# Two attention stages of an eight-stage kernel: 66-row score matmuls with band operands in buffers of their own, and a state scan whose output is turned and summed on TensorE

## The chip, the cores and the metric

The kernel is one program on one core of a Trainium2 chip. The metric is device microseconds of one execution; smaller is better. Five engines work beside each other and are ordered by semaphores: TensorE (PE; its weight loads are PEld), VectorE (DVE), ScalarE (ACT), GpSimd (POOL) and SyncE (SP), which issues all DMAs here.

## The reference, cut to what matters

Eight stages run one after the other on a residual stream of 2048 tokens of 128 features. The change touches two of them. The first is attention over 16 heads of 8 features and two sequences of 1024 tokens, with a score that has two added terms that depend on the bucket of the distance between query and key:

```
rel = make_log_bucket_position(arange(q)[:, None] - arange(k)[None, :], 32, 64)
# scores = (q k^T + q . posk[bucket] + k . posq[bucket]) / sqrt(3 * 8)
# probs  = softmax(scores);  ctx = probs @ v
```

Beyond a distance of 64 the bucket is constant, so both terms depend there on the query or the key alone. Only a band around the diagonal needs its own values.

The other is a state scan (stage `attn_b`), over 2 sequences of 1024 steps, 128 features and 16 states. Per state n, with B and C projections of the input:

```
decay[t] = exp(dt[t] * A[:, n]);   inp[t] = dt[t] * x[t] * B[t, n]
h[t]     = decay[t] * h[t-1] + inp[t]
y[t]    += h[t] * C[t, n];         y = y * sigmoid(z)
```

## The kernel before, in words

**First attention (`attn_a_heads`).** There are 32 pairs of sequence and head, called heads here; each has 8 query tiles of 128 tokens. One tile is a step; s counts steps over two heads, t = s % 8 the tile in its head, n all steps (256). A step's scores are 128 x 1024. Queries and keys come from DRAM, split into bf16 parts that are stacked to 48 rows, and 9 more rows add the constant far term (57 rows). To the right of the diagonal the key operand is `km_s` (one sign of the far term), to the left `kp_s`. In the diagonal tile the two halves of the queries need different signs over 64 keys, so `base` issues two matmuls on 64 query columns there. The band's own values are worked out one head ahead: `band_tiles` multiplies `q_s` and `kp_s` (48 rows) with a table `tb_s`, ACT copies the result to `raw`, POOL turns it into `band`, SP writes `band` to DRAM and reads it back skewed (`window_trip`) as `cwin` (added by DVE) and `pwin` (added by PE as a transposed matmul in `base`).

In step n each engine has a fixed order, written out by hand:

- PE: `base(n)` (L622, L626), `times_v(n-2)` (L648), `add_parts(n-3)` (L657), `turn(n-1)` (L636, 8 transposes of the probabilities), and for t < 4 `band_tiles` (L596, L598) of the next head.
- DVE: add `cwin` (L736), row maximum (L739), `keep_out(n-2)` (L708, the product with V), `keep_turned(n-1)` (L724).
- ACT: `keep_turned(n-1)` (L762, the other half), for t < 4 `keep_band` (L768), then the exponential of step n (L783), which gives `probs_ready`.
- SP, once per head: `load_head` for the next head, as soon as the buffers of the head before are free, then `window_trip`.

`turn(n-1)` waits for `probs_ready` of n-1, `base(n)` for that of n-2, `times_v` for both halves of `keep_turned`, `band_tiles` for `out_kept` of n-2 (it writes the banks that the product with V lies in) and for its operands.

**The scan (`attn_b`).** `attn_b_prepare` normalizes, turns and projects the input and works out dt. `attn_b_scan` has N = 32 rounds k (16 states for each sequence), each on 128 x 1024: PE makes B and C of this state, repeated over all 128 partitions, by matmuls with a repeated weight column (L1594, fp32), DVE forms `inp` (L1633), scans (L1641) and multiplies with C (L1651), ACT gives `decay` (L1615), POOL adds the result to `y` (L1670). `attn_b_finish` multiplies by the gate and projects. Between stages all engines meet at a barrier.

## Time and profile before

| | us |
|---|---|
| three runs | 3325.80, 3340.72, 3362.01 |
| their median | 3340.72 |
| the profiled execution | 3328.67 |
| its span in the trace | 3326.9 |
| granted clock, mean | 0.869 |
| the heads of the first attention | 104.4 to 992 |
| the stage `attn_b` | 1515.8 to 1725.7 |

Times in the trace run from the start of the span. A matmul's end is modelled, so busy PE time says little; the distance from one start to the next says more. The granted clock of TensorE is 1.0 or 0.5 at any moment (2.4 or 1.2 GHz); a stretch that holds both has a mean between. Everything below is from the profiled execution.

### The profile page before, as it was taken

The numbers are of one execution on the slowest core, as the hardware profiler recorded it, in microseconds if no ns is written. First come the engines' busy times: TensorE is split into PE (matmuls) and PEld (weight loads), VectorE is DVE, ScalarE is ACT, GpSimd is POOL, SyncE is SP. The second block draws the span as 40 slices with busy tenths as digits, with TensorE's granted clock in tenths as the row PEclk, the third lists the DMA queues.
The fourth block names the chain that finished last, engine by engine and source line by source line (L and its number), as shares of the span: only waits on it lengthen the run. The fifth ranks groups of instructions, "written<-read, shape, count | busy, mean of one in ns | idle before, by whom it ended". The sixth has DMA issues, their size and how long they took to land. (4 is left out here: it accounts for less than half of the span.)

```text
span 3326.9 us, 63636 instructions
## 1 busy us (share of the span) xinstructions
PE 2613.7 (79%) x22422; PEld 1565.6 (47%) x22422; DVE 2124.3 (64%) x3639; ACT 1490.7 (45%) x2334; POOL 1019.5 (31%) x1347
## 2 busy tenths in 40 slices
PE   3799999999985778775857967964888888876667
PEld 1466666666663564553324734732333333334545
DVE  4476777777777756755978638646666555545454
ACT  2355555555553444433215425421444444443443
POOL 2233333333324414311967017011222222221111
PEclk7598999999997889887988978976888777778898
DMA  7344444444421101100002002014111111100000
GB/s 184 92 111 102 102 114 114 109 115 113 109 71 48 32 15 40 27 14 3 0 29 50 6 24 50 7 40 153 40 38 39 38 38 40 42 12 12 8 12 20
DMA packets 222883, 184.23 MB, mean 55 GB/s; under 512 B 39748, under 2 KB 191896, under 8 KB 220696
## 3 DMA queue, kind: packets, MB, share of 16 engines
q1 hardware_dynamic: 222744, 182.35, 21.5%
q8 instruction: 91, 1.49, 0.2%
q14 instruction: 48, 0.39, 0.0%
HBM read 103.02 MB, written 60.25 MB: 49 GB/s over the span
## 5 line engine op out<-in xcount | busy, mean ns | idle before, releaser
L2238 ACT ACTIVATE dh_probT<-dh_tt 128x1024 f32<-128x1024 f32 x288 | 291.8, 1028 | 370.7 <-PE dh_tt L2010 370.7
L739 DVE TENSOR_REDUCE ah_negmax<-ah_scores 128x1 f32<-128x1024 f32 x256 | 313.5, 1225 | 8.9
L762 ACT ACTIVATE ah_probT<-ah_turned 128x512 f32<-128x512 f32 x256 | 152.9, 597 | 358.5 <-PE ah_turned L636 358.5
L808 POOL TENSOR_TENSOR ah_far<-ah_masks,ah_raw 128x512 f32<-128x512 f32 x128 | 134.3, 1049 | 577.7 <-ACT ah_raw L768 577.3
L2171 DVE TENSOR_REDUCE dh_tile_max<-dh_sa 128x8 f32<-128x1024 f32 x192 | 234.7, 1222 | 108.4 <-PE dh_sa L1975 108.0
L636 PE MATMUL ah_turned<-ident_s,ah_prob 128*128 128x128 f32 x2048 | 287.0, 285 | 1.4 <-ACT ah_prob L783 1.4
L783 ACT ACTIVATE ah_prob<-ah_scores,ah_negmax 128x1024 f32<-128x1024 f32 x256 | 284.0, 1109 | 0.0
L736 DVE TENSOR_TENSOR ah_scores<-ah_scores,ah_cwin 128x256 f32<-128x256 f32 (+1 forms) x256 | 106.6, 416 | 260.4 <-PE ah_scores L622 138.8
L636 PEld LDWEIGHTS ah_turned<-ident_s,ah_prob 128*128 128x128 f32 x2048 | 246.0, 153 | 2.3 <-issue 2.2
L2039 PE MATMUL dh_outp<-dh_probT,dh_v 128*32 128x512 f32 (+3 forms) x1536 | 232.7, 650 | 2.6 <-ACT dh_outT L2243 2.3
L724 DVE COPY ah_probT<-ah_turned 128x512 f32<-128x512 f32 x256 | 176.8, 691 | 22.8 <-PE ah_turned L636 20.7
L2171 DVE TENSOR_REDUCE dh_tile_max<-dh_sb 128x4 f32<-128x512 f32 x192 | 132.0, 688 | 90.5 <-PE dh_sb L1975 90.5
L622 PE MATMUL ah_scores<-ah_km,ah_q 57*64 57x64 bf16 (+5 forms) x640 | 172.9, 278 | 11.4 <-DMA ah_cwin<-aa_win 11.4
L648 PE MATMUL ah_shared<-ah_probT,ah_v 128*32 128x128 f32 x4096 | 170.6, 286 | 1.5 <-DVE ah_probT L724 0.8
L1594 PE MATMUL ab_banks<-ab_xT,bs_wrep 128*128 128x512 f32 x256 | 120.2, 614 | 48.0 <-DVE bs_hc L1651 24.5
L812 POOL TENSOR_TENSOR ah_band<-ah_raw,ah_far 128x512 f32<-128x512 f32 x128 | 151.4, 1183 | 10.0
L626 PE MATMUL ah_scores<-ident_s,ah_pwin 128*128 128x128 f32 x704 | 152.2, 307 | 0.0
L1670 POOL TENSOR_TENSOR ab_y<-ab_y,bs_hc 128x1024 f32<-128x1024 f32 x32 | 134.8, 4214 | 25.1 <-DVE bs_hc L1651 24.9
L2010 PE MATMUL dh_tt<-dh_q_t,dh_k_t 51*128 51x512 bf16 (+3 forms) x768 | 133.3, 384 | 10.3 <-DMA dh_q_t<-dh_max_rows 5.0
L2283 POOL TENSOR_TENSOR dh_gate<-dh_unit 128x1 f32<-128x1 f32 x160 | 31.1, 194 | 351.8 <-ACT dh_probT L2238 351.8
L622 PE MATMUL ah_scores<-ah_kp,ah_q 57*64 57x64 bf16 (+3 forms) x576 | 138.4, 275 | 0.0
L1975 PE MATMUL dh_sb<-dh_k_s,dh_q_s 48*128 48x512 bf16 x192 | 91.2, 475 | 52.9 <-DVE dh_max_rows L2182 27.7
(481 smaller groups left out, 5926.4 us busy)
## 6 DMA issues: line engine op xcount, KB each, us to landing
aa_win<-ah_band SPq DMA_DIRECT2D x128, 256.0 KB, 3.9
ah_pwin<-aa_win SPq DMA_DIRECT2D x128, 192.0 KB, 3.4
ah_cwin<-aa_win SPq DMA_DIRECT2D x128, 192.0 KB, 3.8
ffn0a_v_prev<-ffn0a_v_own SPq DMA_DIRECT2D x14, 520.0 KB, 4.5
ffn1a_v_prev<-ffn1a_v_own SPq DMA_DIRECT2D x14, 520.0 KB, 4.8
dh_q_s<-df_qh SPq DMA_DIRECT2D x64, 96.0 KB
dh_k_s<-df_kh SPq DMA_DIRECT2D x64, 96.0 KB
dh_q_t<-df_qh SPq DMA_DIRECT2D x64, 96.0 KB, 2.4
```

What stands on the lines that cost most here:

```text
L622: mm = pe.matmul(scores[rows, s % 2, bank, c0 - b0:c1 - b0], lhs, rhs, start=j == 0, stop=j == len(todo) - 1 and not turns, skip_group_che ...
L626: mm = pe.matmul(scores[:, s % 2, bank, kt * P - b0:kt * P + P - b0], pwin[:, par, kt, (t - kt + 1) * P:(t - kt + 2) * P], ident[:], start ...
L636: mm = pe.transpose(turned[:, kt, :], prob[:, s % 2, kt * P:(kt + 1) * P], ident[:])
L648: mm = pe.matmul(outp[r:r + VCOLS, :], v_s[:, s // QT, kt, :], probT[:, s % 2, kt, :], start=kt < 4, stop=kt >= 4, tile_position=(0, r), s ...
L724: dve.tensor_copy(probT[:, s % 2, QT // 2:QT, :], turned[:, QT // 2:QT, :]).then_inc(kept_v, 1)
L739: dve.tensor_reduce(negmax[:, s % 2:s % 2 + 1], row, AX.X, ALU.max, negate=True).then_inc(max_ready, 1)
L762: act.activation(probT[:, s % 2, 0:QT // 2, :], turned[:, 0:QT // 2, :], ACT.Copy).then_inc(kept_a, 1)
L783: act.activation(prob[:, s % 2, :], scores[:, s % 2, :, :].rearrange("p b c -> p (b c)"), ACT.Exp, bias=negmax[:, s % 2:s % 2 + 1], accum_ ...
L812: pool.tensor_tensor(dst, pair_of[:, :, :, 0:P], far[:], ALU.add).then_inc(band_kept, 1)
L2039: mm = pe.matmul(outp[r:r + VCOLS, q0:512], v_s[:, par, m, kt, :], probT[:, bank, m, col:col + 512 - q0], start=step == 2 or (step == 0 an ...
L2171: dve.tensor_reduce(dst, src, AX.X, ALU.max).then_inc(s_max, 1)
L2238: act.activation(probT[:, j], tt[:, (TS * par + j) % 2], ACT.Exp).then_inc(exp_done, 1)
```

## The change

**Attention.** The far rows are stacked twice below the 48 (66 rows in all). In `q_s` the upper 9 hold the far term only for the first 64 queries of a tile, the lower 9 only for the last 64, the rest is zero. `kp_s` and `km_s` have the same sign in both. For the 64 keys of the diagonal a new operand `kx_s` has one sign above and the other below, so one matmul on all 128 queries takes the place of two on 64. The score matmuls of both halves come first, the `pwin` transposes after them. `band_tiles` reads `qb_s`, `kb_s` and `tb_s`, buffers of their own, filled to 66 rows with zeros and loaded by `load_band` one head earlier than before. A head now takes 15 DMAs for operands instead of 7. Four memsets on POOL clear the buffers first, and SP waits for them (`ops_clear`). On DVE `keep_out(n-2)` stands ahead of the row maximum.

**Scan.** C is projected with tokens on partitions (`ct`). B (16 states) is projected once, in `attn_b_prepare`, split there by DVE into three bf16 parts (`bparts`, 96 rows), and spread over the partitions by a bf16 matmul with a 0/1 operand `pick`, which POOL writes at the start. Each round PE turns `h` (8 transposes), ACT multiplies each 128 x 128 block by C as its per-partition scale while it copies it to `hcT`, and PE adds it up, turned back, in PSUM by an fp32 matmul with the identity (8 a round). DVE loses the multiplication by C, POOL the addition; DVE multiplies the sum by the gate once per sequence (`keep_y`).

```
 def base(s):  ...
+    cuts = ((0, lo, kp_s[:, par, :]), (lo, lo + 64, None), (lo + 64, SEQ, km_s[:, par, :]))
+            rhs = kx_s[:, par, t, :] if k is None else k[:, c0:c1]
+            mm = pe.matmul(scores[:, s % 2, bank, c0 - b0:c1 - b0], q_s[:, par, lo:lo + P], rhs, start=j == 0, ...)
...
 # sync
+    def load_band(g, par):
+        for dst, src in ((qb_s, qh[g]), (kb_s, kh[g]), (tb_s, tab[g])):
+            sp.dma_start(dst[0:STACK, par, :], src).then_inc(band_ops[par], 16)
     def run(i, first, last):
             g1 = 2 * i + par + 1
+            if not last:
+                load_band(g1 + 1, par)
             since(sp, window_added, QT * (g1 - 1))
             load_head(g1, 1 - par)
             window_trip(g1, 1 - par)
+    sp.wait_ge(ops_clear, 4)
+    load_band(0, 0)
+    load_band(1, 1)
...
 # vector, step n of the attention
+    if not (first and s < 2):
+        keep_out(n - 2, s)
     dve.wait_ge(window_added, n + 1)
     dve.tensor_reduce(negmax[...], row, AX.X, ALU.max, negate=True).then_inc(max_ready, 1)
-    if not (first and s < 2):
-        keep_out(n - 2, s)
...
 # gpsimd
+    pool.memset(q_s[:], 0.0).then_inc(ops_clear, 1)   # and qb_s, kb_s, tb_s
...
 # scan, PE
+    def turn(k):
+        pe.wait_ge(scanned, k + 1)
+        for half in range(2):
+            since(pe, weighed, 2 * (k - 1) + half + 1)
+            for j in range(HALF):
+                mm = pe.transpose(banks[:, 4 + half, ...], h[:, k % 2, t * P:(t + 1) * P], ident[:])
+            mm.then_inc(turned, 1)
+    def add_up(k):
+        for half in range(2):
+            pe.wait_ge(weighed, 2 * k + half + 1)
+            for j in range(HALF):
+                mm = pe.matmul(banks[:, 6 + half, ...], hcT[:, k % 2, t, :], ident[:], start=..., stop=...)
+        mm.then_inc(y_added, 1)
+    for k in range(N):   # after spread(0)
+        if k + 1 < N: spread(k + 1)
+        if k >= 1: add_up(k - 1)
+        turn(k)
 # scan, ACT
+    def weigh(k):
+        since(act, y_added, k - 1)
+        for half in range(2):
+            act.wait_ge(turned, 2 * k + half + 1)
+            for j in range(HALF):
+                mm = act.activation(hcT[:, k % 2, t, :], banks[:, 4 + half, ...], ACT.Copy, scale=ct[:, b * QT + t, n:n + 1])
+            mm.then_inc(weighed, 1)
+    for k in range(N):   # after decays(0), decays(1)
+        weigh(k)
+        if k + 2 < N: decays(k + 2)
 # scan, DVE: scan(k), feed(k + 1); weigh(k) and POOL's additions are gone
```

In the middle of a head without band tiles (t = 5), PE's order before is this. `x8` stands for eight rows alike.

```order
 L636 MATMUL ah_turned<-ident_s,ah_prob 128x128 x8
 L622 MATMUL ah_scores<-ah_kp,ah_q 128x512
 L622 MATMUL ah_scores<-ah_km,ah_q 128x192
 L622 MATMUL ah_scores<-ah_kp,ah_q 128x256
 L622 MATMUL ah_scores<-ah_km,ah_q 64x64
 L622 MATMUL ah_scores<-ah_kp,ah_q 64x64
 L626 MATMUL ah_scores<-ident_s,ah_pwin 128x128 x3
 L648 MATMUL ah_shared<-ah_probT,ah_v 32x128 x8
 L657 MATMUL ah_shared<-ah_gather,ah_outT 128x8
 L636 MATMUL ah_turned<-ident_s,ah_prob 128x128 x8
```

After the change the same step of PE reads so.

```order
 L651 MATMUL ah_turned<-ident_s,ah_prob 128x128 x8
 L636 MATMUL ah_scores<-ah_kp,ah_q 128x512
 L636 MATMUL ah_scores<-ah_kp,ah_q 128x256
 L636 MATMUL ah_scores<-ah_kx,ah_q 128x64
 L636 MATMUL ah_scores<-ah_km,ah_q 128x192
 L641 MATMUL ah_scores<-ident_s,ah_pwin 128x128 x3
 L663 MATMUL ah_shared<-ah_probT,ah_v 32x128 x8
 L672 MATMUL ah_shared<-ah_gather,ah_outT 128x8
 L651 MATMUL ah_turned<-ident_s,ah_prob 128x128 x8
```

One matmul is gone, and none before the product with V has 64 output rows any more. On DVE a steady step of the attention is, before:

```order
 L736 TENSOR_TENSOR ah_scores<-ah_scores,ah_cwin 128x256
 L739 TENSOR_REDUCE ah_negmax<-ah_scores 128x1
 L708 COPY ah_outT<-ah_shared 128x128
 L724 COPY ah_probT<-ah_turned 128x512
 L736 TENSOR_TENSOR ah_scores<-ah_scores,ah_cwin 128x256
```

And after, with the copy of the product with V in second place:

```order
 L751 TENSOR_TENSOR ah_scores<-ah_scores,ah_cwin 128x256
 L723 COPY ah_outT<-ah_shared 128x128
 L756 TENSOR_REDUCE ah_negmax<-ah_scores 128x1
 L739 COPY ah_probT<-ah_turned 128x512
 L751 TENSOR_TENSOR ah_scores<-ah_scores,ah_cwin 128x256
```

The maximum, which ACT's exponential waits for, now stands behind a copy that waits for PE's product with V. In the scan PE has only L1594 (B and C) before; after, two rounds read so:

```order
 L1653 MATMUL ab_banks<-ab_bparts,bs_pick 128x512 x2
 L1674 MATMUL ab_banks<-ident_s,bs_hcT 128x128 x8
 L1663 MATMUL ab_banks<-ident_s,bs_h 128x128 x8
 L1653 MATMUL ab_banks<-ab_bparts,bs_pick 128x512 x2
 L1674 MATMUL ab_banks<-ident_s,bs_hcT 128x128 x8
```

The transposes of round k+1 (L1663) stand behind the sums of round k (L1674), and these wait for ACT.

## Rows read from the trace of the kernel before

**Rows 1.** Windows, L783 alone (two instructions a step): ACT busy, clock, DMA.

```profile
376.40:966.70 590.30, 211.12 (x352) 1.00 0.47 111
```

**Rows 2.** Windows: length, busy us (instructions) by engine, clock, DMA share, GB/s.

```profile
104.40:992.00 887.60, 841.68 (x9052) 571.87 (x9052) 639.96 (x1084) 505.24 (x891) 281.25 (x278) 0.96 0.44 105
2350.00:2900.00 550.00, 476.09 (x3714) 170.84 (x3713) 332.36 (x434) 267.25 (x298) 156.48 (x543) 0.81 0.13 39
```

**Rows 3.** Timeline, PE, a step without band tiles: start, length, instruction.

```profile
578.45 0.22 PE L622 MATMUL ah_scores<-ah_kp,ah_q 57*128 57x128 bf16 x1
578.60 0.21 PE L622 MATMUL ah_scores<-ah_km,ah_q 57*64 57x64 bf16 x1
578.75 0.55 PE L626 MATMUL ah_scores<-ident_s,ah_pwin 128*128 128x128 f32 x3
579.22 0.65 PE L648 MATMUL ah_shared<-ah_probT,ah_v 128*32 128x128 f32 x16
...
580.04 1.07 PE L636 MATMUL ah_turned<-ident_s,ah_prob 128*128 128x128 f32 x8
581.04 0.39 PE L622 MATMUL ah_scores<-ah_kp,ah_q 57*128 57x512 bf16 x1
```

**Rows 4.** Timeline, PE, another stage: full-row fp32, then full-row bf16.

```profile
1152.38 1.06 PE L1275 MATMUL ffn0aw_projp<-ffn0a_wo,ffn0aw_oT 128*128 128x128 f32 x8
1153.28 0.59 PE L1231 MATMUL ffn0aw_scores<-ffn0aw_maskb,ffn0aw_identb 128*128 128x512 bf16 x2
```

**Rows 5.** Timeline, ACT, the same step as rows 3; in brackets idle time before.

```profile
581.15 0.60 ACT L762 ACTIVATE ah_probT<-ah_turned 128x512 f32<-128x512 f32 x1 [1.26 <-PE ah_turned L636]
581.64 1.11 ACT L783 ACTIVATE ah_prob<-ah_scores,ah_negmax 128x1024 f32<-128x1024 f32 x1
582.64 0.20 ACT L783 ACTIVATION_READ_ACCUMULATOR ah_prob<-ah_scores,ah_negmax 128x1 f32 x1
```

**Rows 6.** Timeline, ACT, a step with band tiles.

```profile
571.42 0.60 ACT L768 ACTIVATE ah_raw<-ah_shared 128x516 f32<-128x516 f32 x1 [0.17 <-PE ah_shared L598]
571.92 1.11 ACT L783 ACTIVATE ah_prob<-ah_scores,ah_negmax 128x1024 f32<-128x1024 f32 x1
```

**Rows 7.** Timeline, DVE, the same step as rows 3.

```profile
579.80 1.23 DVE L739 TENSOR_REDUCE ah_negmax<-ah_scores 128x1 f32<-128x1024 f32 x1
580.94 0.28 DVE L708 COPY ah_outT<-ah_shared 128x128 f32<-128x128 f32 x1
```

**Rows 8.** Waits, 350 to 950 us: total, times, longest.

```profile
PE ah_shared L596 <- DMA ah_tb<-aa_tab: 15.8, 22, 1.2
```

**Rows 9.** Timeline, PE, the start of the heads.

```profile
101.82 0.29 PE L596 MATMUL ah_shared<-ah_tb,ah_q 48*128 48x129 bf16 x1 [7.98 <-DMA ah_tb<-aa_tab]
```

**Rows 10.** Groups by line: shapes, count, busy us, mean ns, idle before.

```profile
L2307 POOL MEMSET dh_q_t<- 128x2048 bf16 x1 | 1.8, 1810 | 67.0 <-POOLq L56 67.0
```

**Rows 11.** Timeline, DVE, a steady round of the scan.

```profile
1597.71 2.29 DVE L1641 TENSOR_TENSOR_SCAN bs_h<-bs_decay,bs_inp 128x1024 f32<-128x1024 f32 x1
1599.91 1.26 DVE L1633 SCALAR_TENSOR_TENSOR bs_inp<-ab_banks,bs_brow,ab_dtx 128x1024 f32<-128x1024 f32 x1
...
1602.28 2.29 DVE L1641 TENSOR_TENSOR_SCAN bs_h<-bs_decay,bs_inp 128x1024 f32<-128x1024 f32 x1
```

**Rows 12.** Timeline, PE, 24 fp32 passes of 128 columns (12 matmuls).

```profile
1507.89 2.94 PE L1393 MATMUL ffn0g_banks<-ffn0g_w,ffn0g_hid 128*128 128x128 f32 x24 [0.78 <-DVE ffn_u L1450]
```

**Rows 13.** Timeline, ACT, 128-column activations with a bias column.

```profile
3064.60 0.36 ACT L2653 ACTIVATE ll_k<-ll_banks,ll_kmax 128x128 f32<-128x128 f32 x1
3064.85 0.20 ACT L2653 ACTIVATION_READ_ACCUMULATOR ll_k<-ll_banks,ll_kmax 128x1 f32 x1
```

**Rows 14.** Timeline, the scan's preparation and start.

```profile
1543.85 1.23 DVE L1554 TENSOR_SCALAR ab_dt<-ab_dt 128x2048 f32<-128x2048 f32 x1 [5.20 <-ACT ab_dt L1537]
1547.07 2.29 DVE L1556 TENSOR_TENSOR ab_dt<-ab_dt,bp_pos 128x2048 f32<-128x2048 f32 x1 [1.99 <-ACT ab_dt L1539]
1565.39 2.29 DVE L1641 TENSOR_TENSOR_SCAN bs_h<-bs_decay,bs_inp 128x1024 f32<-128x1024 f32 x1
```

More of the change, by code:

```diff
@@ L620, in base @@
-                        turns = [kt for kt in (t - 1, t, t + 1) if 0 <= kt < QT and b0 <= kt * P < b1]
-                        for j, (rows, c0, c1, lhs, rhs) in enumerate(todo):
-                            mm = pe.matmul(scores[rows, s % 2, bank, c0 - b0:c1 - b0], lhs, rhs, start=j == 0,
-                                           stop=j == len(todo) - 1 and not turns, skip_group_check=True)
-                        for kt in turns:
-                            mm = pe.matmul(scores[:, s % 2, bank, kt * P - b0:kt * P + P - b0],
-                                           pwin[:, par, kt, (t - kt + 1) * P:(t - kt + 2) * P], ident[:], start=False,
-                                           stop=kt == turns[-1], is_transpose=True, skip_group_check=True)
+                        todo = [(max(c0, b0), min(c1, b1), k) for c0, c1, k in cuts if max(c0, b0) < min(c1, b1)]
@@ new lines, in base @@
+                        closed = not any(b0 <= kt * P < b1 for kt in turns)
+                        for j, (c0, c1, k) in enumerate(todo):
+                            rhs = kx_s[:, par, t, :] if k is None else k[:, c0:c1]
+                            mm = pe.matmul(scores[:, s % 2, bank, c0 - b0:c1 - b0], q_s[:, par, lo:lo + P], rhs, start=j == 0,
+                                           stop=closed and j == len(todo) - 1, skip_group_check=True)
+                    for j, kt in enumerate(turns):
+                        bank, at = kt * P // 512, kt * P % 512
+                        last = j == len(turns) - 1 or turns[j + 1] * P // 512 != bank
+                        mm = pe.matmul(scores[:, s % 2, bank, at:at + P],
+                                       pwin[:, par, kt, (t - kt + 1) * P:(t - kt + 2) * P], ident[:], start=False,
+                                       stop=last, is_transpose=True, skip_group_check=True)
@@ L1523, in _ @@
                                   stop=True).then_inc(projected, 1)
+                pe.wait_ge(b_loaded, 64)
+                for c in range(NCH):
+                    if c >= 2:
+                        pe.wait_ge(b_kept, c - 1)
+                    pe.matmul(banks[0:BROWS, 6 + c % 2, :], wb[:], xT[:, c * 512:(c + 1) * 512], start=True,
+                              stop=True).then_inc(b_mm, 1)
+                pe.wait_ge(gate, NCH - 1)
+                for t in range(NT):
+                    mm = pe.matmul(banks[:, 0, t * NSTATE:(t + 1) * NSTATE], xT[:, t * P:(t + 1) * P], wc[:], start=True, stop=True)
+                mm.then_inc(c_mm, 1)
             @block.scalar
@@ L1588, in _, with spread @@
             def _(pe):
-                pe.wait_ge(repeated, 2)
-                def project(i, k, bank, sem):
+                def spread(k):
+                    since(pe, inp_ready, k - 1)
                     for c in range(2):
                         tok = (k // NSTATE) * SEQ + c * 512
-                        mm = pe.matmul(banks[:, bank + c, :], wrep[:, i, k % NSTATE, :], xT[:, tok:tok + 512],
+                        mm = pe.matmul(banks[:, 2 * (k % 2) + c, :], pick[:, k % NSTATE, :], bparts[:, tok:tok + 512],
@@ new lines, in add_up @@
+                def add_up(k):
+                    n = k % NSTATE
+                    if n == 0 and k:
+                        pe.wait_ge(y_kept, k // NSTATE)
+                    for half in range(2):
+                        pe.wait_ge(weighed, 2 * k + half + 1)
+                        for j in range(HALF):
+                            t = half * HALF + j
+                            mm = pe.matmul(banks[:, 6 + half, j * P:(j + 1) * P], hcT[:, k % 2, t, :], ident[:],
+                                           start=n == 0 and j == 0, stop=n == NSTATE - 1 and j == HALF - 1,
+                                           skip_group_check=True)
+                    mm.then_inc(y_added, 1)
@@ L1606, in _ @@
+                pe.wait_ge(picked, 1)
+                spread(0)
+                for k in range(N):
+                    if k + 1 < N:
+                        spread(k + 1)
+                    if k >= 1:
+                        add_up(k - 1)
+                    turn(k)
+                add_up(N - 1)
             @block.scalar
             def _(act):
-                act.wait_ge(loaded, 80)
+                act.wait_ge(loaded, 32)
                 act.activation(a[:], a[:], ACT.Exp).then_inc(a_exp, 1)
@@ L1610, in _, with decays @@
                 act.wait_ge(a_ready, 1)
-                for k in range(N):
-                    if k >= 2:
-                        act.wait_ge(scanned, k - 1)
+                def decays(k):
+                    since(act, scanned, k - 1)
                     tok = (k // NSTATE) * SEQ
```

183 lines of the change are left out of this document (106 added, 77 removed).

## The prediction

> **What bounds the kernel now.** The eight stages run one after the other, so what counts is which wait ends last inside the two stages that change. I read the windows first, then the timeline of each engine in one steady step of the attention, then the waits, and then the same for the scan.
>
> In 590.3 us at a granted clock of 1.0 the exponential of the attention has 352 instructions, two a step, so 22 heads of 8 steps, 26.8 us each [rows 1]. All heads take 888 of 3327 us [rows 2]. In a step without band tiles PE starts the transposes of one step at 580.04 and the next ones 2.95 us later. That time is PE's own: transposes 1.00, scores 1.14, product with V 0.57, sums 0.25 us, each from one start to the next [rows 3]. Part of it is no work. Eight transposes at 0.109 us would take 0.87, but the next matmul, on 57 rows, comes 1.00 after their start; from 128 output columns to 64 takes 0.15 us for 128 streamed columns (0.053 at 2.4 GHz), from 64 back to the full array 0.15 for 64 columns. So a change of the rows or columns in use costs about 0.1 us each time, and a step has four or five, of which those into and out of the product with V stay. That the rows in use and not the data type cause it is seen in another stage: 8 passes of fp32 on 128 rows are followed by a bf16 matmul on 128 rows after 0.90 us, which is 8 times 0.112, with nothing lost [rows 4].
>
> A second loop, through ACT, runs just under that. The transposes start at 580.04; ACT's copy starts at 581.15 (+1.11), the exponential 0.49 later, its accumulator is read 1.00 after that and takes 0.20 [rows 5]; then the next transposes may start, about 0.05 later. Sum 2.85 us. In a step with band tiles ACT also copies them, which puts 0.50 in front of the exponential [rows 6]: 3.35 us. DVE needs about 2.6 us a step and is in neither loop.
>
> In the scan DVE is the bound: 1602.28 less 1597.71 is 4.57 us a round, 2.20 for the scan, 1.18 for `inp`, 1.19 for the product with C [rows 11].
>
> **Attention: PE.** Without the changes of shape the step's PE time is 0.87 for the transposes, about 0.90 for the scores (1024 columns of bf16 at 2.4 GHz 0.43, three transposes 0.33, the change to the product with V 0.10 and its drain), 0.57 and 0.25: 2.6 us, so 0.35 is saved on PE, but only 0.10 on the path, where the loop through ACT takes over at 2.85. In a step with band tiles PE took 3.1 to 3.7 us; band tiles add 0.25, so PE would need 2.85 and the loop takes 3.35. Four steps of each kind make 4 x 2.85 + 4 x 3.35 = 24.8 us a head. Before, the wait for `tb_s` was paid on top: 15.8 us in 22 heads [rows 8], 0.7 each, and it goes since `load_band` runs a head ahead. I take 25.0 a head, 0.2 above the sum as an allowance for the turn from one head to the next, so 1.8 us less. For 29 heads at full clock that is **-52 us**. The ends: if only half of the 0.35 us came about and the band steps kept some wait, a head is 25.8 and the gain 29; at the bare sum it is 58.
>
> The mean clock of all heads is 0.96, so about 71 of 888 us ran at half clock [rows 2], at the start and once near 320 us. There all is PE's own; four changes at 0.1 us in some 13 steps give **-5 us**.
>
> **Attention: the moved copy on DVE.** It waits for PE's product with V, 0.57 us long plus its end, while the add of `cwin` ahead of it takes 0.43: some 0.3 us of waiting and 0.28 of copying [rows 7] now stand before the maximum. From the start S of one step's transposes the next scores are there at S + 1.8 (0.87, 0.76 of scores, a drain), and the maximum 0.8 + 0.28 + 1.17 later, at S + 4.05. ACT wants it at S + 2.85 (the next transposes) + 1.11 + 0.49 = S + 4.45. So 0.4 us of cover is left, and the cost is 0; with the cover gone it would be up to 0.6 us in each of 256 steps. What is queued behind the waiting copy is the maximum and DVE's half of the turned copy. In return `out_kept` comes 1 us earlier, ahead of the band tiles that waited for it.
>
> **Attention: DMAs and start.** A head has 15 operand DMAs instead of 7. By SP's timeline they go out at the head's start at 0.3 to 0.6 us each, some 7 us where it was 3, and the window store that comes next waits for POOL until 9 to 11 us. So the cover is 2 to 4 us, and the cost 0. If the extra traffic delayed each store by 2 us, the windows would still arrive 3 us ahead of use. At the start four memsets come first on POOL: three of 2048 bf16 at 1.81 us [rows 10] and a small one, **+5.9 us** until the first band tiles. Then PE waited 7.98 us for the second head's table, which SP loaded only after the whole first window trip [rows 9]; that load now is among the first: **-8.0 us**.
>
> **Scan: preparation.** After `pos` DVE had 5.20 us of idle time and, during ACT's logarithm, 1.99 [rows 14]. Into the first go four evictions (3.0), the C bias (0.4) and a cast (1.25). But C waits for PE: four B matmuls (0.86 each, fp32, two passes of 0.43) and 16 C matmuls of two passes that cost a weight load each, 32 x 0.12 to 0.13, so it is there about 8.8 us after PE's last projection, 1545.5 by this trace. Then the step at 1543.85 starts at 1547.2: **+3.4**. Into the second idle time go a subtraction of 2.3, two casts of 1.25 and a subtraction of 2.3, 7.1 us where 2.0 were free: **+5.1**.
>
> **Scan: start.** Before, five loads, two copies on DVE and fp32 matmuls led to the first scan at 1565.39 [rows 14]. After: two loads (to 1555.2), `pick` on POOL (2 us), a bf16 matmul pair (0.9 at half clock), `inp` 1.2: first scan at 1559.6, **-5.8**.
>
> **Scan: rounds.** DVE alone would need 2.20 + 1.18 = 3.4 us. PE needs 0.43 (spread), 16 fp32 passes of 128 columns at 0.112 (2.94 less the last one's 0.27, over 23, is 0.116 [rows 12]) = 1.8, and 8 transposes 0.87: 3.1. But PE's order ties them: transposes k+1 stand behind the sums of k, which wait for ACT. From the start of the transposes the first four are through after 0.68. ACT then multiplies eight blocks. A block of 128 columns with a bias column is followed after 0.25 [rows 13]; the trace has no copy with a scale column at this size, and bounds are 0.17 (512-column copies have 0.49 less their 0.43 stream, plus 0.107) and 0.31 (`decay`, 1.06 from one to the next with a scale column for 1024 columns, whose stream is 0.85, plus 0.107). I take 0.27, near the row. The last block starts 7 x 0.27 = 1.89 later and ends 0.37 after: 2.94. Then 0.05 and the second half of the sums, 8 x 0.112 = 0.9: 3.88 us a round, against 4.57. With the bounds: 3.2, so DVE's 3.4, and 4.2. At 3.85 it is 31 x 0.72 = **-22.5**; the bounds give -36 and -12.
> On the price of a scale column the Trainium skill ("ScalarE: Activation LUTs", section What ACT_TABLE_LOAD costs) has 186 ns plus 0.833 a column, 93 more for each operand column, and an overlap of 93 between neighbours. By that a block of 128 follows after 0.29 us, the round would be 4.0 and the gain 17; the sum above keeps to the rows.
>
> The first rounds start at half clock, since PE idles before. There PE needs twice 3.1, 6.1 us; I count two such rounds, **+4**, as the dense fp32 matmuls at this place brought the clock back within one round before. At the end the last round's turn, product, sum and gate take 7.6 us after the last scan's start against 6.9: **+1**.
>
> **Sum.** Attention -52 - 5 + 5.9 - 8.0 = -59. Scan 3.4 + 5.1 - 5.8 - 22.5 + 4 + 1 = -15. Together -74 us: 3328.7 becomes 3255. The profiled execution lies 12 us below the median of the three runs, which spread over 36 us, so on the median's scale it is 3267. I predict **3262 us**, between the two. About 1% (33 us) is what a measurement of this kernel can tell from no change.
>
> **Rival 1, the gaps stay.** If a 66-row matmul lost as much beside the fp32 ones as a 57-row one, only the wait for the table would go (-20), the start (-2), and the scan (-15): 3300. Against it speak the rows of the other stage [rows 4]. Chance 0.07.
>
> **Rival 2, DVE's copy in front binds.** If the product with V itself comes late (it waits for DVE's half of the turned copy, which now follows a later maximum), a step stays at 2.95 to 3.0 and 3.4: a head of 25.6, 35 us saved: 3279. It lies within the range. Chance 0.15.
>
> **Rival 3, the scan runs at half clock.** If the turned scan never got the full clock, its rounds would take 6.1 us: 31 x 2.25 = 70 us more, 3332, no change. In the trace the heads, with 11 fp32 transposes a step, ran 590 us at full clock [rows 1], but also 71 us at half clock with PE busy [rows 2]. In the scan 29% of PE's time would be transposes, the rest fp32 matmuls, which had the full clock there before. Chance 0.07.
> The Trainium skill ("TensorE: Matmul & The Clock Gate", Part 4: PE-mode transpose) states that transposes do not count as PE-busy in the same way and that the full clock does not engage for them. By that rule alone this rival's 3332 would be the time; the trace's 590 us at 1.0, transposes among other matmuls, neither bear it out nor rule it out.
>
> **Rival 4, slower: the heads lose the clock.** PE now waits about 0.25 us in a step of 2.85 for ACT. The later stage at 2350 to 2900 us has PE busy 87% of the time, with waits of this kind, and a mean clock of 0.81, so 38% of it at half clock [rows 2]. If the heads fell to that, 12 of them would take 39 us instead of 25: +168, in all 3430. It decides for slower from 6 heads on (6 x 14 is more than 74). Against it: the same passes are done in less time than before. Chance 0.06.
>
> **How the numbers follow.** The forecast with its own bounds (scan rounds 3.4 to 4.2, heads 24.8 to 25.8, and 12 us either way for the profiled execution against the median) has 0.65, from 3225 to 3290; rivals 1 and 2 fill to 3305; rivals 3 and 4 lie outside but for the near end. Range for 8 in 10: 3225 to 3305. Faster by over 1%: 0.87; within 1%: 0.08; slower: 0.05.
>
> **What the profile after would show.** Starts of the exponential 2.85 apart in steps without band tiles, 3.35 with them, PE's transposes preceded by a wait for `ah_prob`; no wait for `ah_tb`; score matmuls right behind transposes after 0.87. Scan rounds of 3.85 with DVE idle 0.45 each, PE waiting for `bs_hcT`. The forecast is wrong if steps stay at 2.95, if the clock of either stage has more half-speed time than before, or if SP's window store waits behind the operand loads.

## The result, and the profile after

| us | before | after |
|---|---|---|
| median | 3333.26 (4 runs, 3315.83 to 3362.01) | 3227.56 (4 runs, 3224.53 to 3230.54) |
| the profiled execution, span | 3328.67, 3326.9 | 3226.22, 3224.5 |
| first exponential of the heads to the last head's | 862.4 (104.4 to 966.8) | 780.6 (103.0 to 883.6) |
| start of `attn_b` to PE's first transpose in the next stage | 218.5 | 204.0 |

The ratio is 0.9675, with a 95% interval of 0.9603 to 0.9747: faster, by more than the forecast (3262 us; 3228 is just inside the range of 3225 to 3305). Between the two profiled executions lie 102.4 us, where the sum had 74. By stages: heads with their start and end -84.2 (sum: -59), the stretch between heads and scan +1.7, `attn_b` -14.5 (sum: -15), all that follows -5.4. (`attn_b` alone, without the barrier and the norm of the next stage, took 209.9 and 195.4 us.) The last is no effect of the change: that stretch took 1587 to 1593 us in two profiled executions of each kernel. So the scan came out as summed, and nearly all that was missed lies in the heads.

First the windows of the kernel before, cut where the granted clock changes (length, busy us and instructions of PE, PEld, DVE, ACT, POOL, then clock, DMA share, GB/s).

```profile
104.40:151.70 47.30, 45.97 (x292) 30.08 (x293) 21.90 (x34) 16.92 (x30) 10.22 (x10) 0.50 0.25 64
151.72:312.14 160.42, 149.89 (x1674) 102.14 (x1672) 118.40 (x201) 93.65 (x166) 52.43 (x52) 1.00 0.48 113
312.14:339.44 27.30, 27.30 (x178) 17.93 (x177) 12.28 (x21) 9.99 (x18) 9.11 (x9) 0.50 0.30 79
339.45:992.70 653.25, 618.86 (x6916) 421.98 (x6914) 487.74 (x829) 384.66 (x678) 209.50 (x207) 1.00 0.45 106
```

And the same view of the changed kernel, which answers to [rows 2].

```profile
103.00:110.49 7.49, 6.16 (x42) 5.11 (x43) 3.56 (x5) 3.38 (x6) 3.35 (x3) 0.50 0.82 170
110.50:908.50 798.00, 739.06 (x8760) 569.00 (x8758) 641.19 (x1080) 493.94 (x885) 277.99 (x275) 1.00 0.55 128
```

Before, 75 us of the heads ran at 1.2 GHz; after, 7.5. Three heads of before took 42.5, 30.1 and 37.3 us. The other 28 average 26.87; after, the first takes 27.1 and the other 30 average 25.12. So 31 x (26.87 - 25.12) = 54 us come from the pace at full clock, and 27 from the half-speed stretches: (109.9 - 3 x 26.87) less (27.1 - 25.12). In the kernel before, 75 us at half clock thus cost 29 us, 0.4 us for each.

The timeline of PE in a step without band tiles, after, answers to [rows 3].

```profile
568.92 1.09 PE L651 MATMUL ah_turned<-ident_s,ah_prob 128*128 128x128 f32 x8
569.85 0.44 PE L636 MATMUL ah_scores<-ah_kp,ah_q 66*128 66x512 bf16 x2
...
570.84 0.64 PE L663 MATMUL ah_shared<-ah_probT,ah_v 128*32 128x128 f32 x16
571.41 0.39 PE L672 MATMUL ah_shared<-ah_gather,ah_outT 128*128 128x8 f32 x2
571.79 1.09 PE L651 MATMUL ah_turned<-ident_s,ah_prob 128*128 128x128 f32 x8
```

The same step on ACT, answering to [rows 5].

```profile
570.04 0.60 ACT L777 ACTIVATE ah_probT<-ah_turned 128x512 f32<-128x512 f32 x1 [1.18 <-PE ah_turned L651]
570.54 1.11 ACT L798 ACTIVATE ah_prob<-ah_scores,ah_negmax 128x1024 f32<-128x1024 f32 x1
571.54 0.20 ACT L798 ACTIVATION_READ_ACCUMULATOR ah_prob<-ah_scores,ah_negmax 128x1 f32 x1
```

The scores come 0.93 after the transposes (1.00 before) and take 0.99 to the product with V (1.14). ACT's chain reads as summed: transposes 568.92, copy +1.12, exponential +0.50, accumulator +1.00, the next transposes +0.25: 2.87 us.

On DVE the moved copy waits, as said, and this costs nothing (answers to [rows 7]).

```profile
570.81 0.43 DVE L751 TENSOR_TENSOR ah_scores<-ah_scores,ah_cwin 128x256 f32<-128x256 f32 x1
571.54 0.29 DVE L723 COPY ah_outT<-ah_shared 128x128 f32<-128x128 f32 x1 [0.29 <-PE ah_shared L663]
571.75 1.21 DVE L756 TENSOR_REDUCE ah_negmax<-ah_scores 128x1 f32<-128x1024 f32 x1
```

SyncE's timeline of one head shows what the sum had wrong by its cover. The operand loads of this head took 9.2 us, from 504.12 to the end of the pair that is shown first here, and the first window store (L585) follows 0.14 us behind them. The loads of the next head (L560) follow 0.22 us behind the last window load (L590).

```profile
511.58 1.69 SPq L576 DMA_DIRECT2D ah_kx<-aa_kf  x2
513.41 0.96 SPq L585 DMA_DIRECT2D aa_win<-ah_band  x2
517.72 1.35 SPq L590 DMA_DIRECT2D ah_pwin<-aa_win  x2
519.12 1.27 SPq L590 DMA_DIRECT2D ah_cwin<-aa_win  x2
520.53 1.06 SPq L585 DMA_DIRECT2D aa_win<-ah_band  x2
526.10 1.25 SPq L590 DMA_DIRECT2D ah_pwin<-aa_win  x2
527.39 1.27 SPq L590 DMA_DIRECT2D ah_cwin<-aa_win  x2
528.88 0.43 SPq L560 DMA_DIRECT2D ah_qb<-aa_qh  x1
```

Before, SyncE stood 4.7 us a time waiting for GpSimd's band tiles ahead of a store; after, it hardly does. SyncE's waits in 130 to 850 us, before and then after:

```profile
SPq L568 <- POOL ah_band L812: 236.3, 50, 14.1
...
SPq L585 <- POOL ah_band L827: 2.2, 7, 0.5
```

What is left to the queue are the waits for its own stores to land. It has no slack to speak of.

The scan's steady round, DVE and ACT together, answers to [rows 11]: 1543.69 less 1539.77 is 3.92 us, of which DVE waits 0.51.

```profile
1539.77 2.29 DVE L1736 TENSOR_TENSOR_SCAN bs_h<-bs_decay,bs_inp 128x1024 f32<-128x1024 f32 x1 [0.52 <-ACT bs_decay L1698]
1540.45 2.18 ACT L1708 ACTIVATE bs_hcT<-ab_banks,ab_ct 128x128 f32<-128x128 f32 x8 [0.71 <-PE ab_banks L1663]
1541.64 2.19 PE L1674 MATMUL ab_banks<-ident_s,bs_hcT 128*128 128x128 f32 x16 [0.42 <-ACT bs_hcT L1708]
1541.98 1.20 DVE L1729 TENSOR_TENSOR bs_inp<-ab_banks,ab_dtx 128x1024 f32<-128x1024 f32 x1
1542.46 1.20 ACT L1698 ACTIVATE bs_decay<-ab_dt,bs_a 128x1024 f32<-128x1024 f32 x1
1543.69 2.29 DVE L1736 TENSOR_TENSOR_SCAN bs_h<-bs_decay,bs_inp 128x1024 f32<-128x1024 f32 x1 [0.51 <-ACT bs_decay L1698]
```

The decays wait behind ACT's eight products, and these for PE's transposes, which stand behind the sums: the loop that was named, read at its last link. Not every round is like this: one takes 5.40 us at the start, where the clock is at half until 1492.9, one 5.24 where the second sequence begins, and five take 3.5. The start answers to [rows 14].

```profile
1464.06 1.22 DVE L1609 TENSOR_SCALAR ab_dt<-ab_dt 128x2048 f32<-128x2048 f32 x1
...
1472.33 2.29 DVE L1619 TENSOR_TENSOR ab_dt<-ab_dt,bp_pos 128x2048 f32<-128x2048 f32 x1
...
1484.22 2.29 DVE L1736 TENSOR_TENSOR_SCAN bs_h<-bs_decay,bs_inp 128x1024 f32<-128x1024 f32 x1
```

### The profile page after: what moved, and what is told of

It is laid out like the page before. It is cut to its first block and busy times, and to the rows that moved or that the text cites. A ratio compares the mean times of both kernels' runs of the same rounds, so it can differ in the third digit from the quotient of the medians.

```text
span 3224.5 us, 65079 instructions
## 1 busy us (share of the span) xinstructions
PE 2521.0 (78%) x22782; PEld 1621.4 (50%) x22782; DVE 2101.9 (65%) x3613; ACT 1549.0 (48%) x2590; POOL 890.1 (28%) x1319
## 5 line engine op out<-in xcount | busy, mean ns | idle before, releaser
L651 PEld LDWEIGHTS ah_turned<-ident_s,ah_prob 128*128 128x128 f32 x2048 | 220.8, 141 | 39.0 <-ACT ah_prob L798 27.2
L663 PEld LDWEIGHTS ah_shared<-ah_probT,ah_v 128*32 128x32 f32 x4096 | 100.1, 109 | 91.0 <-ACT ah_raw L783 44.5
L723 DVE COPY ah_outT<-ah_shared 128x128 f32<-128x128 f32 x256 | 74.7, 292 | 99.2 <-PE ah_shared L663 99.2
L2059 PE MATMUL dh_sa<-dh_k_s,dh_q_s 48*128 48x128 bf16 (+2 forms) x1088 | 101.9, 279 | 39.9 <-DVE dh_tile_max L2255 30.7
L2094 PEld LDWEIGHTS dh_tt<-dh_q_t,dh_k_t 51*128 51x128 bf16 x768 | 33.9, 98 | 189.5 <-issue 133.0
L641 PE MATMUL ah_scores<-ident_s,ah_pwin 128*128 128x128 f32 x704 | 121.1, 275 | 0.0
```

What stands on the lines that cost most here:

```text
L651: mm = pe.transpose(turned[:, kt, :], prob[:, s % 2, kt * P:(kt + 1) * P], ident[:])
L663: mm = pe.matmul(outp[r:r + VCOLS, :], v_s[:, s // QT, kt, :], probT[:, s % 2, kt, :], start=kt < 4, stop=kt >= 4, tile_position=(0, r), s ...
L2059: mm = pe.matmul(bank_of(m)[:, col:col + tiles * P], q_s[rows, par, qt * P:(qt + 1) * P], k_s[rows, par, k0 * P:(k0 + tiles) * P], start=n ...
L2094: mm = pe.matmul(tt[:, slot, m, col:col + q1 - q0], k_t[rows, par, kt * P:(kt + 1) * P], q_t[rows, par, q0:q1], start=n == 0, stop=n == le ...
```

## The experiments

Question 1: how do the 102 us divide? Question 2: what took the half-speed stretches away, the loads one head ahead or the denser matmuls? Question 3: what bounds the heads and the scan now? Kernels of one group ran on one chip with the kernel before beside them; its median there was 3404.2 us (scan alone, heads alone, order undone, band operands late), 3394.0 (band operands alone, changed kernel again, diagonal twice, ACT told early), 3327.5 (loads between, all three, maximum first, memsets shared) and 3334.4 (issues spread, kernel before again). The heads' time is again from the first exponential to the last head's; a head's first step is the one that ends with its first exponential.

**The scan alone**: heads of before, scan of after.

> The attention heads of the kernel before with the scan of the changed one. If the two parts add up, this stage gives what it gives in the changed kernel (about -14 us, 218.5 to 204.0 us from its start to the next stage), so about 3315 us profiled against 3328.7. Theory A (the 26 us that the forecast missed lie in the heads' half-clock stretches): the heads stay at 26.8 us each at full clock, with half clock up to about 150 us and perhaps again near 320. Rival: the scan part gains more than 14 alone and the rest is chance of the runs; then it is under 3305.

Ratio to before 0.9944 (0.9894 to 0.9994), 3392.1 us. By the measure of the table `attn_b` took 203.4 us: the scan's part is 14 to 15 us, alone or together. The total expected was missed by 90 us, and not by the scan: the old heads, 862.4 us in the first trace, took 955.1 here. After the first head the clock fell 12 times, each time at a head's start, 0.3 to 2.6 us after a wait of PE for the table.

**The heads alone**: heads of after, scan of before.

> The attention heads of the changed kernel with the scan of before. Theory A: heads of 25.07 us, full clock from 110 us to the end of the heads without a break, about -85 us in the heads and 3240 us in all. Rival (the half clock came or went by chance of the run, not by the heads' code): a stretch of half clock appears again within the heads, or the start stays at half clock to about 150, and it is 3255 to 3270.

0.9572 (0.949 to 0.9654), 3259.75 us. `attn_b` took 218.4 as before. The total is 20 us above theory A and inside the rival's 3255 to 3270, but not by the rival's reason: the heads took 798.9 us, at full clock from 108 us on but for one stretch of 7 us. They are slower than in the first trace (780.6) because the step at each head's start takes 3.98 us on average where it took 3.38, with PE waiting for `cwin` or for nothing that the profile shows. The one fall, at 408.5, stands 0.1 us behind such a wait of 1.48 us.

**DVE's order undone** in the changed kernel:

```
+dve.tensor_reduce(negmax...)        # maximum first
 keep_out(n - 2, s)
-dve.tensor_reduce(negmax...)
```

> The changed kernel with VectorE's row maximum ahead of its copy of the product with V again. Theory A: DVE is off the loop of 2.876 us a step, so the steps stay at 2.876 and 3.36 and the time within 5 us of the changed kernel; DVE's 0.3 us wait for the product with V shows up no more or as little. Rival (the new order is what frees the band tiles, which wait for the copied product): steps with band tiles become longer, 0.2 us or more in four of eight, 3250 us or more.

3241.89 us. The changed kernel itself took 3243.77 in the next group, on another chip (below). Steps are 2.875, those with band tiles 3.36. The moved copy costs nothing here and brings nothing: only the step with the third band tile is shorter with the maximum first (3.365 for 3.504), and the head's first step takes it back. Two stretches of half clock of 3.4 us stand behind waits of 1.4 and 1.6 us at a head's start.

**Band operands late** in the changed kernel: the table and its companions are loaded in their own head's time again.

```
-if not last: load_band(g1 + 1, par)
 since(sp, window_added, QT * (g1 - 1))
+load_band(g1, 1 - par)
...
-load_band(1, 1)      # at the start
```

> The changed kernel, but the three band operands of a head are loaded at its own time (after the head before has given its windows back), not one head ahead; 66 rows and own buffers stay. At the start PE then waits about 8 us for the second head's table again. Theory A1 (this wait is what kept the clock down to 150 us before): half clock to about 150, the first two heads 40 and 28 us, +25 us, and 0.5 to 0.7 us a head of waiting, +15: 3265. Theory A2 (the clock follows the denser matmuls of 66 rows): full clock from about 118 us, the wait alone costs 8 and the heads 0 to 15: 3235 to 3250.

0.9914 (0.9881 to 0.9947), 3373.16 us: 131 more than the kernel with the maximum first, beside it on the same chip. Both theories had set this far too low. It brings the wait back and with it the half clock, though all matmuls have 66 rows. PE at the start of a head:

```profile
351.31 0.29 PE L616 MATMUL ah_shared<-ah_tb,ah_qb 66*128 66x129 bf16 x1 [2.85 <-DMA ah_tb<-aa_tab]
...
354.82 1.95 PE L649 MATMUL ah_turned<-ident_s,ah_prob 128*128 128x128 f32 x8
```

The window of the half clock:

```profile
350.95:361.10 10.15, 9.79 (x71) 7.66 (x72) 4.42 (x8) 3.88 (x7) 4.45 (x4) 0.50 0.12 25
```

A wait of 2.85 us, in which the clock falls, and 10 us at half clock (eight transposes take 1.74 to the next start and not 0.93). Such stretches, 3.4 to 13.7 us long, come 23 times; heads take 28.0 to 31.8 us each, 913.9 in all. PE's waits for the table in 130 to 850 us:

```profile
PE ah_shared L616 <- DMA ah_tb<-aa_tab: 59.3, 24, 4.4
```

The changed kernel's heads took 794.5 us (in its second group, below). Of the 119 us between them, 59 lie in the heads' first steps, which hold the wait (5.75 us for 3.85), and 60 in the steps behind them, which do not: about half is what the waits cost in clock.

**The band operands alone**, in the kernel before: buffers `qb`, `kb` of 48 rows, `load_band` one head ahead, nothing else.

> The kernel before with one thing of the change: the band operands (48 rows) in buffers of their own, loaded one head ahead. 57-row and 64-query score matmuls, DVE's order and the old scan stay. Theory A1 (PE's wait for the table at each head's start costs the clock): full clock from about 115 us to the end of the heads, steps at 2.95 and 3.4 to 3.6 us, heads of 26.0 us, so 40 to 110 us less than the kernel before on the same chip, 3290 to 3300. Theory A2 (the denser 66-row steps keep the clock): stretches of half clock stay at most head starts as in the run with the old heads, 3350 to 3400.

0.9652 (0.9589 to 0.9716), 3277.2 us: 117 below the 3394.0 of the kernel before in its group, where all of the change gives 150. Its view of waits has no DMA that PE waits for, and its heads are regular, 26.33 us, at full clock from 110.5 us to the end (in the window below the first 14 us are at half clock).

```profile
96.10:916.60 820.50, 791.86 (x8778) 540.08 (x8779) 620.20 (x1051) 491.19 (x868) 280.95 (x278) 0.99 0.54 122
```

It has 57 rows, 64-query matmuls and steps of 2.954, so the denser matmuls are not what keeps the clock. This and the run before it decide for the wait. Its heads start at 96.1 us, 6.7 before those of the changed kernel in its group (102.8), near the 5.9 priced for the memsets, which it has not.

**The changed kernel again**, in that group:

> The changed kernel once more, beside the next three, since the kernel before took 3375 to 3433 us beside the last four kernels and 3316 to 3362 the first time. If the changed kernel is free of the waits that cost the clock, it moves little: 3225 to 3250. If its heads are bound by the store and load trips of the windows (25.1 us a head), they grow to 25.6 where the transfers are slower, as in the two kernels with its heads in the last four.

3243.77 us, 0.9555 (0.9492 to 0.9617): the same program, 16 us above the first time. Its heads take 25.1 to 26.2 us, the first step of a head 3.85 instead of 3.38; the store of a window lands a little later (median 4.6 us, 4.3 the first time). Two such landings a head make 0.6 us, about what a head has more (25.6 for 25.1); that the landings are the cause is argued from this, not shown.

**The diagonal on 64 queries twice**, in the changed kernel:

```
-rhs = kx_s[:, par, t, :]                     # one matmul, 128 queries
+for rows, key in ((slice(0, 64), km_s), (slice(64, P), kp_s)):
+    pe.matmul(scores[rows, ...], q_s[:, par, lo + rows.start:lo + rows.stop], key[:, par, c0:c1], ...)
```

> The changed kernel, with the 64 keys of the diagonal scored by two matmuls on 64 queries each again (66 rows). If changes of the columns cost 0.1 us each, PE needs 0.15 to 0.2 us more in a step; by the sum PE had 0.25 us of waiting for ACT in a step, so the loop through ACT covers it and the heads stay at 25.1 to 25.6 us. Rival (64-column matmuls are on the loop): 0.1 us a step or more, 25 us in all.

3243.77 us, the same to the last digit; steps of 2.876, and one stretch of half clock of 3.4 us. The loop through ACT covers what the matmuls on 64 columns cost PE, as the sum said. `kx_s` and three of the operand DMAs earn nothing while that loop binds.

**The kernel before again**, one execution, for its trace:

> The kernel before once more, for its trace. Theory A1: half clock in the heads always begins right after a head's first steps in which PE waited for the table, and the longest waits go with it; the heads without such a wait stay at full clock. How many heads are hit differs from look to look, with the landing times of the transfers. Rival: half clock begins in places without a wait.

3381.61 us, 53 above the first trace. Of its 32 heads, 22 ran at full clock throughout. Outside the first head the clock fell six times, at 167.1, 279.8, 368.5, 484.6, 703.0 and 914.7, each 0.7 to 2.5 us after PE came out of its wait for the table at a head's start, never elsewhere. Two such waits:

```profile
166.39 0.23 PE L596 MATMUL ah_shared<-ah_tb,ah_q 48*128 48x129 bf16 x1 [2.22 <-DMA ah_tb<-aa_tab]
...
701.75 0.23 PE L596 MATMUL ah_shared<-ah_tb,ah_q 48*128 48x129 bf16 x1 [1.43 <-DMA ah_tb<-aa_tab]
```

And the head ahead of the second wait, and the stretch behind it:

```profile
675.20:702.80 27.60, 25.46 (x286) 17.34 (x284) 20.04 (x34) 15.89 (x30) 9.09 (x9) 1.00 0.48 109
703.00:829.30 126.30, 126.30 (x810) 82.12 (x809) 58.48 (x98) 44.48 (x80) 27.21 (x27) 0.50 0.27 70
```

Behind a wait of 1.43 us came 126 us at half speed: three heads of 42 to 44 us instead of 27, some 50 us more, with PE busy without a gap. Not every such wait does this: after 1.64 us at 512.36 the clock stayed. The time at half clock within the heads was 75, 216 and 287 us in the three traces of the old heads (first, this one, scan alone), and the heads took 862, 919 and 955 us, 0.4 to 0.5 us more for each us. So the kernel before is a lottery from run to run, 3306 to 3382 us on this chip, and the odds differ between chips, 3375 to 3425 where the scan alone ran. The changed kernel stays within 6 us on one chip. The fall at 312.1 in the first trace [rows 2] reads the same, 0.6 us after a wait:

```profile
311.51 0.23 PE L596 MATMUL ah_shared<-ah_tb,ah_q 48*128 48x129 bf16 x1 [1.22 <-DMA ah_tb<-aa_tab]
```

**ACT told after four transposes**, in the changed kernel:

```
 mm = pe.transpose(turned[:, kt, :], ...)
+if kt == QT // 2 - 1: mm.then_inc(half_turned, 1)
...
-act.wait_ge(probs_turned, n + 1)
+act.wait_ge(half_turned, n + 1)       # keep_turned: its half is complete
```

> The changed kernel, but ACT is told after the first four of the eight transposes (the half that it copies), not after the last. The loop through ACT (transposes, copy, exponential, 2.876 us a step) loses 4 x 0.109 = 0.44 us, so DVE and PE (2.6 to 2.7 us) bind. If the engines alone set a head, it is 8 x 2.65 + 4 x 0.4 = 22.8 us and the kernel 3160. Rival: SyncE's chain of window stores, waits for them, loads and operand loads has no slack: in the changed kernel the loads of the next head follow the last window load by 0.2 us. Then heads stay at 24.8 to 25.6 us, PE waits for a DMA at head starts, and the time stays within 15 us.

3242.81 us: no gain, the rival's case. Steps fell to 2.82 (DVE's loop, with 0.40 us of waiting for the product with V) and 3.11, but a head's first step took 3.3 to 7.5; heads are 24.1 to 28.3 us, and nine short stretches of half clock came back, all behind waits of 1.4 to 2.1 us at a head's start. SyncE's chain sets the head. So with 66 rows and no wait for the table, the clock falls when PE waits this long for the windows.

**Operand loads between the window's stores and loads**, in the changed kernel:

```
 sp.dma_start(dst, band[...]).then_inc(win_stored, 16)
+load_head(g, par, slice(6 * half, 6 * half + 6))
 sp.wait_ge(win_stored, 64 * g + 32 * (half + 1))
```

> The changed kernel with one thing moved: SyncE issues the 12 operand loads of the next head in two lots of six, each after a window store and ahead of the wait for that store to land, where it stood idle for 4 to 6 us. Theory B (SyncE's chain of stores, waits and loads sets the head where transfers are slow: 25.6 us irregular against 25.07): heads become regular at 25.07 to 25.15 us, no wait for cwin at the head's start, 3225 to 3232. Rival (the transfers themselves are too slow, whatever the order of issue): heads stay irregular at 25.5 or more.

3229.53 us, 0.9713 (0.9658 to 0.9768), heads 25.1 us. It settles nothing by itself: the kernel before is as fast in its group as where the changed kernel took 3227.56, so the changed kernel may well have these times there anyway.

**All three**: loads between, ACT told early, and in the scan `turn(k)` ahead of `add_up(k - 1)`.

> The last kernel, plus ACT told after four transposes, plus in the scan the transposes of a round ahead of the sums of the round before. Theory B: with SyncE's chain off the path the heads keep what ACT's earlier start gives: 2.82 us a step, 3.11 with band tiles, 24.1 a head, 30 us less than the kernel before this. Scan: the loop transposes, products, sums, transposes is cut, so DVE sets the round at 3.4 to 3.5 us instead of 3.92, 14 us less. In all about 3185. Rivals: the heads stay at 25 (no gain there), or the scan is bound by ACT (2.2 for the products and 1.1 for the decays, with its waits) at 3.7 or more.

3203.08 us, 0.9634 (0.9578 to 0.9689). It is 18 us above the 3185 expected. Heads take 24.5 us (760.5 in all, 781.4 in the run before it): 21 us of the 30 expected there, the rest is a wait for `kx`, now the last load. The scan's round is 3.51; from the start of `attn_b` to the next stage's first transpose it is 194.2 us, 10 less where 14 were expected. DVE now runs without a wait:

```profile
1531.91 2.29 DVE L1740 TENSOR_TENSOR_SCAN bs_h<-bs_decay,bs_inp 128x1024 f32<-128x1024 f32 x1
...
1534.11 1.22 DVE L1733 TENSOR_TENSOR bs_inp<-ab_banks,ab_dtx 128x1024 f32<-128x1024 f32 x1
...
1535.42 2.29 DVE L1740 TENSOR_TENSOR_SCAN bs_h<-bs_decay,bs_inp 128x1024 f32<-128x1024 f32 x1
```

**The same, maximum first**, and then **the memsets shared** between GpSimd and DVE:

> The same with VectorE's row maximum ahead of its copy of the product with V, as before the change. With ACT told after the last transpose this made no difference to a step (2.876 both ways). With ACT told early, VectorE is the loop at 2.82 us, of which 0.4 is its wait for the product with V in front of the maximum; theory: with the maximum first this wait goes and a step takes 2.5 to 2.65, a head 22.8 to 23.5, 3140 to 3160. Rival (the band tiles and the product with V, which then wait longer, take it back): steps with band tiles 3.3 or more and no gain on the kernel before this.

> The same, with the three large memsets at the start shared: GpSimd clears one and the table, VectorE the other two, side by side. If the memsets are on the path of the first head, as the run with the band operands alone suggests (its heads start at 96.1 us, 6.7 earlier than with the memsets), 3 to 4 us go from the start of the heads. Rival: another transfer of the start is as late, and nothing changes.

3209.12 and 3208.73 us: no gain on 3203 from either. Steps did fall to 2.72, but the head's first step rose to 4.7, and PE's wait for `kx` (130 to 850 us, with the maximum first) is

```profile
PE ah_scores L638 <- DMA ah_kx<-aa_kf: 27.9, 28, 1.7
```

The faster the engines, the longer they wait: SyncE sets a head at 24.9 us. These 28 waits, of 1.0 us on average, cost the clock once, for 3.4 us behind the longest. With the memsets shared the heads start 3.8 us earlier (98.2), which the noise between runs hides in the total.

**SyncE's issues spread**, with the maximum first and then with the copy first:

```
+load_head(g, par, slice(0, 6))          # while waiting for the first band tiles
 sp.wait_ge(band_kept, ...); first store
+load_head(g, par, slice(6, 12))         # behind the first store
...
 second store
+load_band(g + 1, 1 - par)               # behind the second store
```

> The last kernel (ACT told early, maximum first, memsets shared, scan with transposes first) with SyncE's issues spread once more: six operand loads of the next head while it waits for the first band tiles, six behind the first window store, the three band loads behind the second. In the last three kernels PE waited for the last operand, kx, at the head's first step (4.64 us instead of 3.35). Theory B (order of issue alone): that step falls to 3.4 us, a head to 23.6, 40 us less than the last kernel: 3165 to 3175. Rival (the transfers, not their order, set a head at 24.9): the wait moves to cwin or pwin at the head's first or fourth step and the time stays above 3195.

> The same with the copy of the product with V ahead of the maximum, as in the change. Its steps were 2.82 us against 2.72, the step with the third band tile 3.54 against 3.36: 0.5 us more a head, so 15 us above the kernel beside it. Rival: no difference, as without the early word to ACT.

3175.21 us, 0.9553 (0.949 to 0.9615), and 3187.18 us, 0.9582 (0.9519 to 0.9645). With the issues spread the heads are regular at 23.8 and 24.2 us and PE waits for no transfer; it was the order of issue, not the speed of the transfers. Of the 40 us expected 34 came, between groups whose kernel before differs by 7 us: the head's first step is 3.57, not 3.4. Maximum first is now worth 12 us, as its steps (2.72 against 2.82, 3.36 against 3.54) say. The first of the two is the best version: 52 us, 1.6%, below the changed kernel's median of 3227.56, which is from another group with the kernel before at 3333.26. Its heads as one window:

```profile
99.90:839.40 739.50, 705.17 (x8529) 546.34 (x8530) 632.45 (x1051) 494.02 (x868) 281.57 (x278) 1.00 0.60 139
```

## Why the prediction was right in direction and short in size

- **The step that failed is the term "The mean clock of all heads is 0.96 ... -5 us".** It let the 71 us at half clock stand and priced only their gaps. The three heads that held them went from 109.9 to 77.5 us, -32.4 where -5 stood. The 28 others gave -49.4, where -52 stood for 29; together -81.8 for a forecast of -57. The cause is shown: the late table, for which PE waits at a head's start, is what makes the clock fall in the heads. The prediction knew this wait [rows 8, 9] and priced it at its length, 0.7 us a head; its larger price is what follows it. With the band operands a head early and nothing else changed the clock holds; with them late and 66 rows it falls. None of the forecast's signs on the clock could show this, since they asked only for more time at half clock.
- **Heads at full clock:** right. 25.0 us a head forecast, 25.12 measured; loop 2.85, measured 2.876; with band tiles 3.35, measured 3.36 (3.50 in the third, where DVE's order counts). PE's saving is off the path, as forecast: with the diagonal split again nothing changes, since ACT's loop binds. How much PE itself saves, no run shows.
- **DVE's moved copy at 0:** right; undoing it changes nothing. It costs something only later: with ACT's loop cut and SyncE's issues spread it is 12 us.
- **DMAs at 0 from a cover of 2 to 4 us:** the value held in the first trace by luck, as the reason did not. The loads take 9.2 us and not some 7, and the store stands right behind them: of the signs of being wrong that the forecast named, this one came. Where windows land later, the same kernel is 16 us slower, and it took the whole gain of ACT's early start. The sum asked when windows arrive and not how long SyncE's own round is, 25 us.
- **Start:** -2.1 forecast, -1.4 measured; the memsets at 5.9 agree with the 6.7 between runs with and without them.
- **Scan:** preparation +3.4 and +5.1 forecast, +2.7 and +5.1 measured; start -5.8, measured -6.4; rounds 3.85 forecast, 3.92 measured, by the loop that was named (the working gave 3.88, and 31 x 0.72 is 22.3, not 22.5). The 31 rounds together gave -19.7 for -18.5, the end +3.9 for +1; from the first scan to the next stage that is -15.8 for -17.5. That the total agrees to 1 us is in part luck of such misses. The products with a scale column follow each other after (2.18 - 0.36)/7 = 0.26 us; 0.27 was taken. By the Trainium skill ("ScalarE: Activation LUTs", What ACT_TABLE_LOAD costs) it would have been 0.29, an estimate from its figures; the measurement is below that.
- **Rivals:** 1 and 2 are out, steps are 2.876. Rival 3 is out: from 1500 to 1600 us the scan ran at a clock of 1.00, with eight transposes in each round:

```profile
1500.00:1600.00 100.00, 89.34 (x667) 74.67 (x665) 87.75 (x53) 81.58 (x229) 0.00 (x0) 1.00 0.00 1
```

  The rule of the Trainium skill ("TensorE: Matmul & The Clock Gate", Part 4: PE-mode transpose), by which the full clock would not engage for transposes, does not decide here: fp32 and bf16 matmuls stand between them, and the clock was 1.00. Rival 4 had the right subject and the wrong sign: it feared for the clock from waits of 0.25 us in each step, which cost nothing, while single waits of 1.0 to 2.6 us had been costing it all along.

## What to carry to other kernels

Where the clock of a stretch is below 1.0, find each fall and read what PE waited for just ahead of it: a wait of one or two microseconds there can cost far more than its length, and a kernel whose runs spread by 1 to 3% may have one. A queue that issues everything needs its own round summed like an engine's, issues and waits for landings together; loads that nobody waits for yet belong in its waits. A signal given as soon as the half that the reader needs is ready cost nothing here, but brought nothing until the queue behind it had room.

## What the runs showed of the hardware that was not expected

- After a fall the clock stayed down for 3.4 to 126 us, in the same code, the longest time with PE busy 100% (703.0 to 829.3 in the second trace of the kernel before). A step of 2.95 us then takes 5.27.
- One program differed by 16 us (0.5%) between two groups. What moved in its trace is the landing of its windows and what waits for it.
- The longer PE stood idle, the more often the clock fell. In the heads of all 17 traces together, from 115 us on and at full clock, PE had 160 idle gaps of 0.9 us or more, and the clock fell inside one or within 3 us behind it 58 times. No fall in the heads stands elsewhere.

| PE idle, us | gaps | with a fall |
|---|---|---|
| 0.9 to 1.2 | 74 | 2 |
| 1.2 to 1.5 | 33 | 11 |
| 1.5 to 1.8 | 19 | 13 |
| 1.8 to 2.2 | 11 | 9 |
| over 2.2 | 23 | 23 |

- Length alone does not decide: 0.95 us at 366.0 was followed by a fall in the second trace of the kernel before, 1.64 us at 512.4 was not. What else decides stays open, and no run varied the length by itself.
